# Holding back GpSimd's lead over the table supertiles in the last edge layer

**Trace summary.** How to read it: one execution, slowest core, us unless ns; L and a number is a source line. 1 busy time by engine, 2 the same in 40 slices (tenths; PEclk the granted TensorE clock), 3 DMA queues, 4 the chain that set the end, 5 groups by cost and what they waited for, 6 DMA issues and landing times. The chain is left out here.

```text
span 4354.4 us, 77744 instructions
## 1 busy us (share of the span) xinstructions
PE 3614.2 (83%) x28548; PEld 2115.4 (49%) x28548; DVE 2705.3 (62%) x6415; ACT 1311.1 (30%) x2874; POOL 1920.7 (44%) x1856
## 2 busy tenths in 40 slices
PE   6787879999998378898888896672889989898898
PEld 4566645544554134444444453340555555554555
DVE  8999953322212257676666674451777777776777
ACT  6999920011000023232222331340222222221222
POOL 1000006830000447677777750267356666666650
PEclk9999989998998689899888997765889889998898
DMA  5444468653366312222222226861122222222221
GB/s 149 83 83 83 67 267 301 220 231 118 150 250 259 89 37 51 47 52 50 49 49 51 51 53 208 291 225 16 42 39 44 47 41 44 44 44 39 44 44 40
DMA packets 471195, 445.62 MB, mean 102 GB/s; under 512 B 357553, under 2 KB 406609, under 8 KB 459675
## 3 DMA queue, kind: packets, MB, share of 16 engines
q1 hardware_dynamic: 389178, 391.82, 28.9%
q0 software_dynamic: 55216, 38.70, 6.1%
q10 hardware_dynamic: 26417, 10.05, 0.9%
HBM read 346.18 MB, written 95.85 MB: 102 GB/s over the span
## 5 line engine op out<-in xcount | busy, mean ns | idle before, releaser
L1814 POOL DMA_INDIRECT rows<-typed_table,ring x640 | 777.2, 1214 | 357.2 <-issue 184.1
L2239 PE MATMUL l_ps_g<-ring,h_part 128*128 128x512 f16 x2660 | 645.1, 401 | 114.3 <-issue 85.0
L1408 PE MATMUL L_ps<-ring,L_T 128*128 128x448 fp8e4 (+1 forms) x4606 | 669.0, 384 | 38.2 <-DMA ring<-adj 34.0
L2205 POOL DMA_INDIRECT ring<-typed_table,l_idxA x384 | 397.7, 1036 | 282.8 <-PE l_ps_x L2326 172.2
L1875 DVE TENSOR_TENSOR dinvB<-G,tyh 128x1024 f16<-128x1024 f16 x244 | 288.2, 1222 | 371.3 <-ACT G L1862 256.4
L1408 PEld LDWEIGHTS L_ps<-ring,L_T 128*128 128x128 f16 (+1 forms) x4606 | 327.1, 104 | 366.7 <-issue 59.4
L2205 POOL DMA_INDIRECT l_rows<-typed_table,l_idxA x384 | 392.2, 1021 | 234.9 <-PE l_ps_x L2326 127.3
L2239 PEld LDWEIGHTS l_ps_g<-ring,h_part 128*128 128x128 f16 x2660 | 272.1, 103 | 456.5 <-issue 194.8
L2245 ACT ACTIVATE l_sel<-l_ps_g 128x512 f16<-128x512 f32 x380 | 226.1, 597 | 839.7 <-PE l_ps_g L2239 418.1
L620 PE MATMUL cells<-keys,lows 128*128 128x147 f16 (+5 forms) x2744 | 370.1, 281 | 122.1 <-DVE keys L581 109.4
L2220 DVE TENSOR_SCALAR ring<-l_krow,W 128x1024 f16<-128x1024 f16 x570 | 234.9, 481 | 292.6 <-remote 174.9
(11 more groups left out here) (369 smaller groups left out, 4429.4 us busy)
## 6 DMA issues: line engine op xcount, KB each, us to landing
ring<-adj SPq DMA_DIRECT2D x67, 2744.0 KB, 11.1
adj<-ring SPq DMA_DIRECT2D x14, 2744.0 KB, 9.0
typed_table<-ring SPq DMA_DIRECT2D x49, 765.0 KB
ring_fifth<-src_div_mod_rows SPq DMA_DIRECT2D x122, 256.0 KB
l_krow<-src_div_mod_rows SPq DMA_DIRECT2D x95, 256.0 KB
l_trow<-type_row SPq DMA_DIRECT2D x106, 180.0 KB
attr<-in_he POOLq DMA_DIRECT2D x25, 512.0 KB, 5.8
klast<-last_keys SPq DMA_DIRECT2D x81, 128.0 KB
```

Of the source, the lines that this page charges most:

```text
L1408: ins = pe.matmul(bank[at:at + rows, 0:CH], d["T"][q][:, k, 0:rows], ring[r][:, k, :], start=n < side, stop=n >= NT - side, tile_position= ...
L1814: r_tok_[g] = r_in[b].by(pool.indirect_dma_start(rows[b][:, j, :], None, t1_dram, bass.IndirectOffsetOnAxis(ap=idxA[:, k * SUP + j:k * SUP ...
L2205: rt_tok[g] = r_in[b].by(pool.indirect_dma_start(table_rows[b][:, j, 0:RC], None, t3_dram, bass.IndirectOffsetOnAxis(ap=idxA[:, k * SUP + ...
L2239: ins = pe.matmul(ps_g[p][:, 0:HE], parts[p][:, j, :], hot[b][:, j, h * HE:(h + 1) * HE], start=j == 0, stop=j == GJ - 1)
```

**Starting point.**

| | before |
|---|---|
| runs, us | 4390.01, 4401.0, 4409.82 |
| median, us | 4401.0 |
| profiled execution's own time, us | 4358.17 |
| its span, us | 4354.4 |
| PE busy | 3614.2 us (83%) |
| DVE busy | 2705.3 us (62%) |
| POOL busy | 1920.7 us (44%) |
| ACT busy | 1311.1 us (30%) |
| POOL, indirect DMAs of table rows (L2205) | 768, from 2927.2 to 4231.8 us |

**Computes.**

```python
W_rel = jnp.matmul(w_comp, V).reshape(num_rels, in_dim, out_dim)
h_src = h[src]
z_src = h_src @ Ws.T
z_dst = h[dst] @ Ws.T
z_e = he @ Ws.T
e = jnp.concatenate([z_src, z_e, z_dst], axis=1) @ Wa.T
msg = jnp.einsum('ei,eio->eo', h_src, W_rel[rel_type]) * e
h_out = jax.ops.segment_sum(msg, dst, num_segments=n_nodes)
```

**Change tried.** A table supertile g may run ahead of the last one added up by `lead` supertiles at most: 3 for g up to 3, then one more with every four supertiles, and 12, the number of buffers, from g = 36 on. The first three (g = 0, 1, 2), which have no earlier table supertile to wait for, wait until TensorE has gathered the rows of the matmul supertile two back in the stream. Buffers, transfers and arithmetic stay as they are.

```diff
+FIRST_LEAD = 4
...
-            def fetch_table_rows(g):
+            def fetch_table_rows(g, i):
                 b, k = g % RT, GK[g]
...
-                if g >= RT:
-                    pool.wait_ge(*a_tok[GK[g - RT]])
-                elif g >= RT - RG:
+                lead = min(RT, FIRST_LEAD + g // 4 - 1)
+                if g >= lead:
+                    pool.wait_ge(*a_tok[GK[g - lead]])
+                elif by_matmul[i - 2]:
+                    pool.wait_ge(*gat[i - 2, HALVES - 1])
+                if RT - RG <= g < RT:
                     pool.wait_ge(*slot_free[max(r for r in range(PLAIN) if r % RG == g - (RT - RG))])
                 for j in range(SUP):
                     rt_tok[g] = r_in[b].by(pool.indirect_dma_start(
...
                     for g in after[i]:
-                        fetch_table_rows(g)
+                        fetch_table_rows(g, i)
```

**Forecast.** TensorE was taken to set the pace in most of the last layer. 85 us saved from the stall less 25 for the growing lead gave 60 to 65 us off 4401: 4338 us, range 4295 to 4380.

**Effect.** The kernel needs nearly the same time, 0.48% more.

The kernel did not get faster. Over 42 runs each the median went from 4366.86 to 4384.01 us; the ratio is 1.0048 with a 95% interval of 1.0028 to 1.0068, so about half a per cent slower. The profiled execution of the changed kernel took 4377.47 us, with a span of 4373.7 us (before: 4358.17 and 4354.4).

A forecast was written before the change was run, and what follows sets the result against it.

The forecast's parts named there:

- The first burst's stall: Last layer, 2950 to 3050: TensorE busy 14.2 us only while GpSimd issues twelve table supertiles; should go, about 85 us lost there.
- semaphore increments getting through slowly: Reading of the stall from 2927 to 3050: TensorE's signals delayed while GpSimd issues continuously; one result read 35 us late.
- The change cuts the burst into pieces of eight DMAs: Start of the last layer: pieces of about 10 us, each held by TensorE's progress, so the stall should go.
- rows would come in time: Last layer: each row is fetched about two iterations before its use, so the short lead suffices.
- I charge an estimated 2 to 4 us for each of the eight, some 25 us: While the lead grows from 4 to 12: cost of eight supertiles issued beyond those consumed, as pairs back to back.
- the 9.2 us wait of one ScalarE instruction: At 3162.8, after closely spaced fetches: ScalarE's wait, cited beside the estimated charge of 2 to 4 us for each extra supertile.
- GpSimd has slack later, 65 us busy in 100: Later in the last layer: GpSimd has idle time, given in support of rows coming in time.
- The strongest way to the other side: First 36 table supertiles: near-continuous issuing costs 2.4 us each, gives back 85 us, ends at 4401; within 0.5% had 0.11.

**Why the prediction was wrong.**

The prediction said 4338 us, some 60 us faster; measured are 4384.01 against 4366.86 us, a ratio of 1.0048 (1.0028 to 1.0068).

The main cause: each indirect DMA that GpSimd issues beyond the steady pace of eight for each table supertile holds the other engines up by about 1.5 us, at whatever time it is issued, and the change only puts off such DMAs. It saved 91 us at the layer's start, and paid 110 us back over the 36 table supertiles in which the lead grows from 3 to 12, nine growths of 12.2 us each. With the lead held at 4 eight of the nine growths never have to be paid for: that kernel took 4299.3 us, a ratio of 0.984 (0.9778 to 0.9901). And 64 superfluous indirect DMAs put into it, with the lead unchanged, cost 93 us; to let the lead jump from 4 to 12 at the same place cost 94 us. With GpSimd kept busy there for 91 us by memory fills instead, TensorE went on working (busy 38.5 of the first 40 us) until its rows were used up.

Point by point:

- The first burst's stall, and that it would go: right. TensorE's busy time from 2950 to 3050 went from 14.2 to 76.6 us. I had counted 85 us; the layer was 91 us ahead at the first table supertile. Why TensorE stalls I had read as its semaphore increments getting through slowly. That is neither shown nor ruled out: where 64 superfluous DMAs were issued, its own instructions started only every 1.40 us, so there it was the instructions that were held up, and not only their signals.
- "The change cuts the burst into pieces of eight DMAs": not quite. The first supertiles had gone out as 8 and 16, but the lead of 3 let numbers 3, 4 and 5 go out as 24 DMAs without a pause, from 3009.8 to 3042.2, and the sum of number 2 came 29.7 us after that of number 1, which fell into that stretch.
- That rows would come in time with a lead of three: right. With lead 4 throughout TensorE was busy 92.5 us of 100 from 3250 to 3350, against 91.9 with twelve, and from table supertile 11 to 75 it took 862 us, against 864 with twelve.
- "I charge an estimated 2 to 4 us for each of the eight, some 25 us": this is the step that failed, the price of letting the lead grow. The mechanism was named, its size was wrong by three to six times: 12.2 us each, and nine times, since the lead grows from 3 and not from 4, 110 us in all. I had looked at the 9.2 us wait of one ScalarE instruction and charged a part of it, without a reason for the part. I should have taken the price from the burst itself: it had cost 85 us and had built up nine supertiles of lead beyond three, some 9 us for each, and the change was going to build up the same nine.
- "GpSimd has slack later, 65 us busy in 100": wrong as a reading. With the 0.3 us between two DMAs it is issuing for about 82 us of 100 in that window, and for some 78 on average (8 x 1.3 = 10.4 us for each table supertile of some 13.3 us). In the run where the growth was spread, one DMA more for each table supertile, there was a pause after nearly every nine DMAs, and yet each extra one cost 1.7 us (124 us for 72). The idle time was not free.
- The strongest way to the other side was what happened: I wrote that the growing lead could give back the whole 85 us, and gave it too little weight. At 2.4 us for each of 36 supertiles it was still too low; it was 110 / 36 = 3.1 us.
- The profiled execution of before was 43 us under the median of three that I started from, and over 42 runs the median was 4366.86. That shifts the absolute time by 34 us, and not the sign.

**What to carry to other kernels.**

A deep prefetch is a debt if its issuing slows those who are to be fed: delaying or spreading it doesn't help, only not building it up does. Ask how little lead the consumers need (here 3 to 4 supertiles, not the twelve that fit the buffers), and cap it there. When a burst costs something, price the same work at its new place by what the burst cost for each piece, and not by a single wait that looks small.

**What the runs showed of the hardware.**

While GpSimd issues indirect DMAs without a pause, TensorE comes down to one instruction every 1.40 us, though it waits for no semaphore and its instructions are 0.1 to 0.4 us long. It was seen in the run with 64 superfluous DMAs. There GpSimd issues without a pause from 3641.6 to 3743; from about 3656 single instructions of TensorE come some 0.7 us apart, from about 3679 on weight loads and matmuls start at intervals of 1.40 us (3691.49, 3692.89, 3694.29 and so on), and full pace is back at about 3755 only, 12 us after the last DMA. Where the lead jumped from 4 to 12 the trace has the same 1.40 us. In the lighter bursts of the change single instructions came some 0.7 us apart. GpSimd's own DMAs stay at 0.94 us plus 0.30 in the long bursts, and 91 us of memsets on GpSimd had no such effect.

In the kernel before, ScalarE's reads of row gathers came 19.60 us apart during the burst. Each gather there is 7 matmuls and 7 weight loads, and 14 x 1.40 is 19.6. The numbers fit, but the trace doesn't show it so: its records have the seven matmuls within 3.1 us. Whether TensorE ran them late or its signals came late is open there.

A second effect goes the other way: table supertiles follow 13 to 14 us apart while GpSimd issues, and 11 us apart once it is through with its DMAs (seven times in a row in the kernel before, after its last one at 4232.7) or fills memory instead (twice).

What resource the two share is open. Two candidates can be struck off. It is not the load of the DMA engines, which is lower in the stall than in the steady stage of the same run:

```profile
core 0: us, PE busy (x) PEld busy (x) DVE busy (x) ACT busy (x) POOL busy (x), PEclk, DMA share, GB/s
3660.00:3750.00 90.00, 12.24 (x42) 4.14 (x42) 2.28 (x6) 0.38 (x2) 63.05 (x66) 0.50 0.13 12
3800.00:3890.00 90.00, 83.98 (x651) 52.45 (x650) 69.12 (x159) 19.54 (x46) 54.61 (x54) 0.86 0.25 45
```

And it is not TensorE's clock: the granted clock was still 0.93 from 3655 to 3660, when the instructions had begun to come apart (20 matmuls in 5 us), and fell to 0.50 only after that; in the stall a matmul of 0.37 us fills a small part of the 1.40. The Trainium skill, "SBUF — State Buffer", section "Who interferes with whom", has as its single rule that only the port pair shared by VectorE and GpSimd causes contention, and adds that "PE and ACT never wait on anyone". It speaks of SBUF's ports, and VectorE was idle in the stalls (0.00 us busy from 3650 to 3700 where the lead jumped from 4 to 12), so that pair is not what held TensorE up; as a rule for what may overlap, it misses this case, and the measurement decides.
